# Prologue of a modulated-convolution chain: ten products of zeros, w1 loaded first, R's last sum on VectorE, other places for five splits

### What does this kernel compute?

```python
def _layer(x, style, w, b, mw, mb, typ):
    s = style @ mw.T + mb
    weight = SCALE * w * s[:, None, :, None]
    demod = lax.rsqrt(jnp.sum(weight * weight, axis=(2, 3)) + EPS)
    weight = weight * demod[:, :, None, None]
    if typ == 'same':
        out = vmap(_conv_same)(x, weight) + b[None, :, None]
    elif typ == 'upsample':
        out = _blur(vmap(_conv_up)(x, ...) + b[None, :, None], 2.0 * blur_k, (1, 1))
    elif typ == 'downsample':
        out = vmap(_conv_down)(_blur(x, blur_k, (2, 2)), weight) + b[None, :, None]
    return out

def _block(x, style, ...):            # TYPES = same, upsample, same, downsample
    out = x
    for i, typ in enumerate(TYPES):
        out = _layer(out, style, weights[i], biases[i], mod_w[i], mod_b[i], typ)
    return out

# x: (64, 64, 1024) f32, cond_512: (64, 128) f32
for k in range(4):
    x = x + _block(x, cond_512, ...)
```

### What was edited?

In six places: five more products of zeros behind the first styles; w1's load issued ahead of the modulation weights; `xhi(1)` behind `vhi(0)`, and `w3hi(1)` behind `ghi_first(0)` on ScalarE; the first `gscale` ahead of `xlo(1)` on VectorE; R's last sum on VectorE behind `w3first_low` in place of GpSimd; on GpSimd, `w0l` ahead of `rl`.

```diff
             first_styles((3, 1, 0)).then_inc(s["Sp"], 1)
-            idle_products(5)
+            idle_products(10)
             pe.wait_ge(s["wsq"], 1)
...
             act.dma_start(pk[0:C, 0, OFF_WT:OFF_WT + K * C], taps[0, 0:C, 0:K * C]).then_inc(s["wa2"], 16)
+            act.dma_start(pk[:, 0, OFF_W1T:OFF_W2], pack[0, :, OFF_W1T:OFF_W2]).then_inc(s["w1t"], 16)
             act.dma_start(pk[:, 0, 0:OFF_W1T], pack[0, :, 0:OFF_W1T]).then_inc(s_pack[0], 16)
-            act.dma_start(pk[:, 0, OFF_W1T:OFF_W2], pack[0, :, OFF_W1T:OFF_W2]).then_inc(s["w1t"], 16)
...
             xhi(0)
-            xhi(1)
             root(PARTS[1], 2)
             vhi(0)
+            xhi(1)
             zhi(0)
+            ghi_first(0)
             w3hi(1)
-            ghi_first(0)
             xhi(2)
...
             w3first_low()
+            dve.wait_ge(s["rp"], 3)
+            dve.tensor_tensor(rf[0][:, RJ], rf[0][:, RJ], rf[1][:, RJ], ALU.add).then_inc(s["rf"], 1)
             dve.wait_ge(s["var0"], 1)
...
             dve.wait_ge(s["bx0"], 1)
+            gscale(0, slice(0, 1)).then_inc(s["gp0"], 1)
             xlo(1)
-            gscale(0, slice(0, 1)).then_inc(s["gp0"], 1)
             zlo(0)
...
-            counts, open_ = {"w3q": 1, "w3l": 1}, {}
+            counts, open_ = {"w3q": 1, "w3l": 1, "rp": 2}, {}
...
             link(pool.tensor_tensor(etmp[:, RJ], w, c, ALU.mult))
-            link(pool.tensor_tensor(rf[1][:, RJ], rf[1][:, RJ], etmp[:, RJ], ALU.add))
-            pool.wait_ge(s["w3l"], 1)
-            sig(pool.tensor_tensor(rf[0][:, RJ], rf[0][:, RJ], rf[1][:, RJ], ALU.add), "rf")
-            pool.wait_ge(s["rhi"], 1)
-            fence()
-            sig(pool.tensor_tensor(rl[:, 0, RJ], rf[0][:, RJ], rh[:, 0, RJ].bitcast(F32), ALU.subtract), "rl")
+            sig(pool.tensor_tensor(rf[1][:, RJ], rf[1][:, RJ], etmp[:, RJ], ALU.add), "rp")
+            pool.wait_ge(s["rf"], 1)
             pool.wait_ge(s["w0hi"], 1)
             sig(pool.tensor_tensor(w0l[:, 0], w0f[:, 0], w0h[:, 0].bitcast(F32), ALU.subtract), "w0l")
+            pool.wait_ge(s["rhi"], 1)
+            sig(pool.tensor_tensor(rl[:, 0, RJ], rf[0][:, RJ], rh[:, 0, RJ].bitcast(F32), ALU.subtract), "rl")
```

### What does the profiler show before the change?

One profiled execution on the slowest core, in us unless ns is written; L12 is line 12 of the kernel. 1 busy time (PEld: TensorE's weight loads), 2 busy tenths in 40 slices (PEclk: granted clock), 3 DMA queues, 4 the chain that ended last, 5 costly groups with the idle time before them and its releaser, 6 DMA issues.

```text
span 1375.4 us, 20154 instructions
## 1 busy us (share of the span) xinstructions
PE 1369.2 (100%) x7112; PEld 1149.8 (84%) x7112; DVE 1024.7 (75%) x1592; ACT 721.6 (52%) x1206; POOL 328.5 (24%) x592
## 2 busy tenths in 40 slices
PE   9999999999999999999999999999999999999999
PEld 7888888888888888888888888888888888888887
DVE  7868977777776896776767789677677676776775
ACT  5554545544445554554553555445446565565564
POOL 3201053322322111321122111141112332222210
PEclk9999999999999999999999999999999999999999
DMA  7333133331333213333223331333332064123311
GB/s 251 127 108 102 53 119 115 112 115 40 115 115 108 90 65 116 116 112 115 66 96 114 102 110 55 112 108 119 115 108 93 1 146 146 58 106 115 115 47 69
DMA packets 75362, 140.82 MB, mean 102 GB/s; under 512 B 6720, under 2 KB 8896, under 8 KB 75264
## 3 DMA queue, kind: packets, MB, share of 16 engines
q1 hardware_dynamic: 74896, 139.26, 29.9%
q10 hardware_dynamic: 368, 0.28, 0.1%
HBM read 71.94 MB, written 67.24 MB: 101 GB/s over the span
## 4 chain that ended last, share of the span: by engine, by line
PE 98%; issue 0%; DVE 0%; POOL 0%; DMA 0%; ACT 0%; ACTq 0%; DVEq 0%; POOLq 0%
PE ps L440 96%; PE ps L574 1%; PE ps L368 0%; PE ps L583 0%; PE ps L564 0%; PE ps L592 0%; DMA pk<-pack_in 0%; PE ps L393 0%; POOL w3q L1192 0%; ACT w3h L720 0%; DVE scr L1060 0%; POOL scr L1177 0%; POOL rl L1180 0%; DVE scr L842 0%; DVE w3q L1030 0%
## 5 line engine op out<-in xcount | busy, mean ns | idle before, releaser
L707 ACT ACTIVATE zh<-ps,t_bx 128x512 fp32r<-128x512 f32 x256 | 176.5, 690 | 600.3 <-PE ps L440 597.6
L440 PE MATMUL ps<-zh,gh 128*128 128x512 f32 (+1 forms) x1028 | 409.3, 398 | 0.7 <-ACT gh L746 0.7
L440 PE MATMUL ps<-zl,gh 128*128 128x512 f32 (+1 forms) x1028 | 405.0, 394 | 0.0
L440 PE MATMUL ps<-zh,gl 128*128 128x512 f32 (+1 forms) x1028 | 281.9, 395 | 0.0
L933 DVE SCALAR_TENSOR_TENSOR zl<-ps,t_bx,zh 128x512 fp32r<-128x512 f32 x256 | 190.9, 746 | 80.3 <-ACT zh L707 80.3
L440 PEld LDWEIGHTS ps<-zh,gh 128*128 128x128 f32 x1028 | 193.6, 188 | 45.6 <-issue 1.1
L440 PEld LDWEIGHTS ps<-zh,gl 128*128 128x128 f32 x1028 | 193.5, 188 | 44.8
L440 PEld LDWEIGHTS ps<-zl,gh 128*128 128x128 f32 x1028 | 193.7, 188 | 43.7 <-issue 0.2
L942 DVE SCALAR_TENSOR_TENSOR X<-ps,t_D,X 128x511 f32<-128x511 f32 x255 | 190.3, 746 | 47.2 <-PE ps L440 46.8
L927 DVE SCALAR_TENSOR_TENSOR xl<-X,t_S,xh 128x513 fp32r<-128x513 f32 x256 | 197.8, 773 | 8.3 <-ACT xh L695 6.1
L1198 POOL TENSOR_TENSOR w3h<-w3q,w3h 64x256 fp32r<-64x256 f32 x63 | 49.6, 787 | 643.1 <-ACT w3h L720 639.9
(11 more groups left out here) (189 smaller groups left out, 1870.6 us busy)
## 6 DMA issues: line engine op xcount, KB each, us to landing
out_x<-X SPq DMA_DIRECT2D x255, 256.5 KB, 2.9
X<-out_x SPq DMA_DIRECT2D x96, 513.0 KB, 6.8
X<-x_in SPq DMA_DIRECT2D x32, 513.0 KB, 6.7
pk<-taps_in SPq DMA_DIRECT2D x3, 512.0 KB, 11.6
pk<-pack_in SPq DMA_DIRECT2D x3, 352.0 KB, 11.6
pk<-sets_in SPq DMA_DIRECT2D x4, 128.0 KB, 2.1
xe<-ends_in SPq DMA_DIRECT2D x1, 256.0 KB, 10.6
pk<-taps_in SPq DMA_DIRECT2D x2, 96.0 KB, 4.3
```

The lines of the kernel that those rows point to most:

```text
L440: return pe.matmul(out_ap, a, b, start=first, stop=last, skip_group_check=True)
L707: act.activation(zh[n % 2][:, ZPAD:ZPAD + M], ps[:, ZP + n % 2, :], IDENT, bias=tab["bx"][:, k, b:b + 1]).then_inc(s["zhi"], 1)
```

### How long did it take before?

| what | value |
|---|---|
| median of 3 runs | 1377.9 us |
| lowest, highest | 1377.8, 1378.72 us |
| profiled execution's own time | 1377.24 us |
| its span in the profile | 1375.4 us |
| TensorE busy (PE) | 1369.2 us, 7112 products |
| VectorE busy (DVE) | 1024.7 us |
| ScalarE busy (ACT) | 721.6 us |
| GpSimd busy (POOL) | 328.5 us |
| TensorE's share of the chain that ended last | 98% |

### What was expected?

The prediction took TensorE to bound the kernel, through the first convg's start, with VectorE limiting the gain ahead of it. Terms +0.35 -1.15 -0.3 = -1.1 us gave 1376.8 us, range 1375.4 to 1378.3.

### Faster or slower?

The kernel needs nearly the same time, 0.15% less.

| | before | after |
|---|---|---|
| median | 1377.89 us (22 runs) | 1375.72 us (22 runs) |
| lowest, highest | 1377.31, 1378.72 us | 1374.67, 1377.42 us |
| profiled execution's own time, span | 1377.24, 1375.4 us | 1375.15, 1373.3 us |
| first convg begins | 21.65 us | 19.12 us |
| last VectorE step on the output begins | 1372.42 us | 1369.96 us |

The ratio of after to before is 0.9985, with a 95% interval of 0.9979 to 0.9992: 2.17 us, or 0.16%, faster. From the first convg to the last step on the output both kernels take the same: 1372.42 - 21.65 = 1350.77 us, and 1369.96 - 19.12 = 1350.84 us. So the difference was made ahead of the first convg, which begins 2.53 us sooner. The two profiled executions' own times are 2.09 us apart: from the start of the last step to the end it took 5.19 us after and 4.82 before (1375.15 - 1369.96 and 1377.24 - 1372.42).

What follows compares the result with a forecast made beforehand.

Steps and rivals of the forecast that it cites:

- no change beyond 0.2% as the likeliest: Whole kernel: time stays within 0.2% of before, chance 0.88; slower 0.03.
- All that counts is when the first convg begins; the rest shifts one for one.: TensorE hardly waits once the first convg begins at 21.65 us; everything behind should shift with that start.
- The five added products cost 1.07 us and make V end 0.8 us later.: TensorE before V: 1.07 us of added work, less 0.25 us of wait for w3h, delays V about 0.8 us.
- Conv0 is pushed by 0.35 us.: TensorE at conv0: V's delay fills the idle 0.48 us and pushes conv0's 13.36 us start by about 0.35 us.
- The clock rises near 15 us, which gives 1.15 us.: TensorE without idle before V and conv0: 2.4 GHz comes 2.3 us sooner, giving back half, 1.15 us.
- bound of 2.7 us for a full-speed clock from V on: TensorE from V on: even a full-speed clock saves only about 2.7 us.
- the small chance of a gain beyond 0.2%: Whole kernel: faster by over 0.2%, given a chance of 0.09.
- The reordered ScalarE and the earlier w0l and R sum are worth 0.3 us.: Ahead of the first convg: reordered ScalarE, earlier w0l and R sum together gain some 0.3 us more.
- The earlier w1 is worth under 0.2 us.: Load order: w1 ahead of the modulation weights gains under 0.2 us, as styles wait behind other products anyway.
- VectorE's t_bx bounds the start of the G scaling.: VectorE: G scaling cannot start before t_bx, which ended at 17.81 us and comes up to 0.35 us later.
- The gscale ahead of xlo(1) may hold back zlo(0).: VectorE: the G scaling put ahead of xlo(1) may delay zlo(0), making the 1.1 us gain less; no size given.
- The other side: the clock rises no sooner, 1378.5 us.: Strongest opposing case: clock unchanged, V's 0.8 us delay runs through VectorE to the first convg; about 1378.5 us.

### Why was the prediction right in the total and wrong in how it came?

The forecast was 1376.8 us in a range from 1375.4 to 1378.3, no change beyond 0.2% as the likeliest. Measured: 1375.72 us against 1377.89. The time lies in the range, and 0.16% is within 0.2%; but the gain is 2.17 us where 1.1 was forecast, and it does not come from where the forecast put it. That the total fits is in part luck.

The names: V and G are the filter products of the first four samples, conv0 and convg the two convolutions of a sample, R the other factor of G besides V. ScalarE writes the high parts (xh, rh, gh, w3h), VectorE xl, the low part of x; w3q is the scaled factor that w3h is taken from. gscale is VectorE's scaling of G, and it needs t_bx.

The main cause of the gain is that two waits in a row, both ahead of the first convg, went together. The first held conv0: R's last sum on GpSimd (11.32 to 12.19 us before) held rh and xh on ScalarE, so TensorE idled 0.48 us, and its lower level lasted until 17.3 us; with that idle gone and five products of zeros as before, the rise came near 16 us in two traces. The second held the first gh: ScalarE did w3h ahead of it, w3h waited for GpSimd's w3q until 19.75 us, and w3q for VectorE's second xl. Three traces with w3h ahead of gh show what that does: before, with R's sum and w0l alone, and in the changed kernel with w3h put back ahead of gh, G ended at 19.43, 18.73 and 17.06 us, and the first convg began at 21.65, 21.75 and 21.46. With this order, a sooner G is lost.

With the first wait taken away alone (R's sum on VectorE, w0l, the low part of conv0's weights, sooner) the kernel took 1377.70 us beside 1378.13, and TensorE waited 1.46 us for gh instead of 0.67. With the orders of ScalarE and VectorE alone it took 1378.28 us. With both, and neither the ten products nor the earlier w1, it took 1376.72 us beside 1378.09. With the one line that held gh put back into the changed kernel, it took 1378.91 us.

The remaining microsecond comes with the ten products or with the earlier w1, either of them: 1375.84 us without the ten, 1375.54 us with the old load order, 1375.66 and 1375.72 us with both. These last four cannot be told apart. The step from 1376.72 to them rests on medians of eleven runs taken on two occasions, and the 95% intervals of their ratios to the kernel before overlap (0.9980 to 0.9998, and 0.9977 to 0.9995 without the ten).

Point by point:

- *All that counts is when the first convg begins; the rest shifts one for one.* Right. From the first convg to the last step on the output it is 1350.77 us before and 1350.84 us after.
- *The five added products cost 1.07 us and make V end 0.8 us later.* The first half holds: the demodulation products began at 8.98 us instead of 7.91. The second fails: the clock rose during them, they took 1.42 us instead of 2.19, and V began at 10.34 us, where it had begun at 10.35, and ran at the higher level from there on. The forecast worked with 0.21 us for each product, but the time that it names, 6.55 to 7.9 us for five, gives 0.27; 0.21 us is the distance of V's products (10.70 to 10.91 us), and five more did add 1.07.
- *Conv0 is pushed by 0.35 us.* This step failed, in sign: it began at 12.42 us instead of 13.36. The forecast took conv0's start from V's end alone, though the trace before named ScalarE's xh as its releaser; xh hung on R's sum, and that is what the change moved.
- *The clock rises near 15 us, which gives 1.15 us.* The rise came near 9.3 us in one trace and near 10.2 in a second. But this is not where the gain lies: with ten products and nothing else the rise was as early, TensorE then waited 1.16 us for xh and 0.73 for w0l, fell back to the lower level from 15.9 to 19.1 us, and the kernel took 1377.87 us beside 1378.05. With five products and the rest of the change it took 1375.84 us, and the rise came at 12.3 us. The term was credited to the wrong edit: of the traces in which the rise came early, the one with the long waits ahead of and within conv0 lost it, and those with short ones (0.63 us in the changed kernel) kept it. The forecast's bound of 2.7 us for a full-speed clock from V on comes with no working. From 10.35 to 17.31 us, less 0.48 us of idle, TensorE had 6.5 us of products at the lower level, and half of that is 3.2 us; so the small chance of a gain beyond 0.2% stood on a bound that was too tight.
- *The reordered ScalarE and the earlier w0l and R sum are worth 0.3 us.* Mis-sized: together they measured 1.4 us, the sooner rise near 16 us with them. The forecast gave no working for the 0.3 us; the idle for gh in the trace before was 0.67 us. That idle was small only because G was late too; once G came sooner it grew to 1.46 us, and to 2.25 us in the changed kernel with that line back.
- *The earlier w1 is worth under 0.2 us.* With the ten products it is worth nothing that can be measured (1375.54 us without it). With five it is: 1375.84 us with it, 1376.72 without, 0.9 us in two comparisons on different occasions. Its way in the traces of these two is not the styles: R's first sums on GpSimd end sooner, VectorE's Newton step beside them is held for less time (0.29 us instead of 0.80), and the first w3q begins at 8.23 us instead of 8.92, so V follows the demodulation without a gap, at 10.03 us instead of 10.42. The clock then rose at 12.3 us instead of 15.9; that the closed gap is the reason was not shown.
- *VectorE's t_bx bounds the start of the G scaling.* It did not bind: t_bx ended at 16.56 us instead of 17.81, and gscale waited 0.71 us more for TensorE. VectorE set the pace earlier: the chain of waits after runs through its R sum, reciprocal, vf and xl from 10.58 to 13.65 us.
- *The gscale ahead of xlo(1) may hold back zlo(0).* It held back xlo(1) instead: TensorE waited 0.30 us for the second xl, and for no zl.
- *The other side: the clock rises no sooner, 1378.5 us.* It rose sooner in all traces with ten full products. Its ground, that the small products had not raised the clock before, was seen again: with five of the ten replaced by small ones the rise came near 14.2 us, and the kernel took 1377.10 us.

On the clock, the Trainium skill ("TensorE: Matmul & The Clock Gate", Part 1) says that the lower level is the resting state and that activity releases it, and that the moment of release shifts from run to run, since the monitor does not start with the kernel. The traces agree on both: the level was low in the first 9 us of both kernels and went up after full-size work, and the same products at the same times had the rise at 17.3 us in the kernel before and near 18.9 with the orders of ScalarE and VectorE alone changed. These two lie 1.6 us apart, more than the half microsecond to either side that this section gives for the shift; here the traces decide.

On the Newton step, the Trainium skill ("SBUF — State Buffer", "SBUF: two separate sides") says that VectorE and GpSimd share a pair of ports that one instruction holds to its end while the other waits, where VectorE's has two inputs in SBUF and GpSimd's reads SBUF, as here. The traces agree: before, with GpSimd's sum ending at 7.95 us, the step that began at 7.23 ended at 8.03; after, with the sum ending at 7.34, the step that began at 7.13 ended at 7.42.

### What carries over to other kernels?

A wait is priced by the trace only as long as the work in front of it stays where it is. Before an edit is called small, ask what the wait becomes when the edit ahead of it succeeds: two edits worth nothing alone (1377.70 and 1378.28 us beside 1378.13) were worth 1.4 us together, and leaving one out of the full set cost 3.2 us. Products of zeros can raise TensorE's clock, but they stand in front of the next real product, and what they raise can be lost at the next waits, as with the ten products alone. Take the waits away first, and then see whether the products are still worth their time: here they were worth nothing with the earlier w1 (1375.84 us without them, 1375.72 with), and about 1.2 us without it (1376.72 and 1375.54).

### What did the runs show of the hardware?

- The clock fell behind some waits and not behind others. After idle stretches of 1.16 and 0.73 us ahead of conv0's first and second pair (ten products alone) the products of 256 columns went from 0.28 to 0.41 us; after a single wait of 2.25 us (w3h back ahead of gh) those of 512 columns went from 0.39 to 0.63 us. After waits of 0.63 us (the changed kernel), 0.74 us (with five products) and 1.46 us (R's sum and w0l alone, where the next products of 512 columns took 0.39 to 0.40 us) it stayed up. That wait of 1.46 us is longer than either of the two of the ten products alone.
- The granted clock in the profile read 1.00 in the first 20 us of both traces, while products of 256 columns followed each other at 0.21 us in one stretch and at 0.12 in another; in these traces the level has to be read from the durations.
- Small products (64x64 weights, 64 columns) kept TensorE busy without idle from 7.9 to 11.1 us in one trace, and the clock did not rise in it; with full-size products in the first 1.1 us of that stretch it rose near 9.3 us.
- The changed kernel's times spread over 2.75 us (1374.67 to 1377.42), those of before over 1.4 us. The rise at 9.3 us in one of its traces and 10.2 in another accounts for 0.44 us of it in the first convg; what the rest comes from was not shown.
